# Attention's head: gates' sigmoid, first maximum and first exponential placed ahead of the output weights' split and the second query head in the orders of ScalarE, VectorE and GpSimd

## The diff under test

ScalarE rounds `wo` right after the fourth block's cast. After the last logits copy it loads the sigmoid's table, takes the sigmoid, and loads the exponential's table; the second query head's rounding (`start_block(3)`) follows the first slot's exponential. VectorE takes the first slot's maximum ahead of the sum of the gates. GpSimd takes the low part of `wo` in the first step's slot 8 (2 * TB) instead of before the first slot. All operations are otherwise the same; the two table loads, which ScalarE had before without being written, are now written.

```diff
@@ gpsimd: before the steps, and in the step @@
                     if i == 0:
                         pool_cut_weight(pl, "wv", 0)
-                pool_cut_weight(pl, "wo", 0)
 
                 def step(g, b, hk, first, last):
                     for s in range(SLOTS):
...
                             pl.wait_ge(s_gc, g)
+                        if first and s == 2 * TB:
+                            pool_cut_weight(pl, "wo", 0)
                         if s == WK_AT and b == NB - 1 and not last:
@@ scalar @@
+                OTHERS = {0: "wq", 2: "wv", 3: "wo"}
+
                 def other_weights(n):
-                    if n in (0, 2):
-                        act_cut_weight(act, "wv" if n else "wq", 0)
+                    if n in OTHERS:
+                        act_cut_weight(act, OTHERS[n], 0)
 
                 norm.act(act, logits, start_block, after_hi=other_weights)
-                start_block(len(START))
-                act_cut_weight(act, "wo", 0)
+                act.preload_act_table_set("sigmoid_and_others")
                 act.wait_ge(logits.s_t, 1)
                 act.activation(both[:, :, :], psum[4].rearrange("p (t g) -> p t g", t=NT), ACT.Sigmoid).then_inc(s_gs, 1)
+                act.preload_act_table_set("exp_and_others")
...
                         exps(g, s)
+                        if first and s == 0:
+                            start_block(len(START))
@@ vector @@
-                dve.wait_ge(s_gs, 1)
-                dve.tensor_tensor(gate[:, :, :], both[:, :, 0:H], both[:, :, H:2 * H], ALU.add).then_inc(s_gt, 1)
 
                 def step(g, b, hk, first, last):
                     for s in range(SLOTS):
                         maxima(g, s)
+                        if first and s == 0:
+                            dve.wait_ge(s_gs, 1)
+                            dve.tensor_tensor(gate[:, :, :], both[:, :, 0:H], both[:, :, H:2 * H], ALU.add).then_inc(s_gt, 1)
```

## The computation

```python
x = x + attn(layernorm(x))          # the second of six sublayers

def attn(hidden_states, Wq, Wk, Wv, Wo, Wkc, Wgslc, Wgswa):
    g_slc = sigmoid(hidden_states @ Wgslc.T)
    g_swa = sigmoid(hidden_states @ Wgswa.T)
    q, k = rope(hidden_states @ Wq.T), rope(hidden_states @ Wk.T)
    v = hidden_states @ Wv.T
    scores = where(causal, q @ k.T * D ** -0.5, -inf)
    a = softmax(scores) @ v
    g = g_slc + g_swa                # one gate per token and head
    return (g * a) @ Wo.T
```

## The kernel as it stood

| | |
|---|---|
| time, median of 3 runs | 2377.51 us (2372.89 to 2380.14) |
| profiled execution, its own time | 2372.04 us |
| its span, first to last instruction | 2370.3 us |
| TensorE matmul busy | 2153.3 us (91%) |
| VectorE busy | 1725.2 us (73%) |
| ScalarE busy | 1124.5 us (47%) |
| GpSimd busy | 1167.4 us (49%) |
| mean granted TensorE clock | 0.967 |

### Profiler output for the unedited kernel

One profiled execution on the slowest core, in us unless ns is written; L12 is line 12 of the kernel. 1 busy time (PEld: TensorE's weight loads), 2 busy tenths in 40 slices (PEclk: granted clock), 3 DMA queues, 4 the chain that ended last, 5 costly groups with the idle time before them and its releaser, 6 DMA issues. The chain is left out here.

```text
span 2370.3 us, 35560 instructions
## 1 busy us (share of the span) xinstructions
PE 2153.3 (91%) x11892; PEld 1645.8 (69%) x11892; DVE 1725.2 (73%) x3386; ACT 1124.5 (47%) x2208; POOL 1167.4 (49%) x1035
## 2 busy tenths in 40 slices
PE   7999879999999999999979999899797989968898
PEld 5787768888888888888867778678332434323687
DVE  6454367777776767677766553677999999999776
ACT  5333255555555555555534332331565555644431
POOL 2222265666565656566522222252178787867342
PEclk9999989999999999999989999999799999899999
DMA  3000110000000000000020000100110111110101
GB/s 112 1 1 1 35 30 1 4 12 4 8 4 13 10 2 1 1 1 1 2 76 1 1 1 1 31 25 1 49 36 32 36 37 36 32 36 27 36 21 36
DMA packets 35512, 46.94 MB, mean 20 GB/s; under 512 B 6833, under 2 KB 24497, under 8 KB 35330
## 3 DMA queue, kind: packets, MB, share of 16 engines
q1 hardware_dynamic: 35330, 44.65, 6.1%
HBM read 42.41 MB, written 2.23 MB: 19 GB/s over the span
## 5 line engine op out<-in xcount | busy, mean ns | idle before, releaser
L2246 POOL TENSOR_TENSOR mamba_state_times_C<-mamba_state,mamba_C_on_all 128x512 f32<-128x512 f32 x256 | 342.3, 1359 | 129.3 <-DVE mamba_state L2708 91.4
L1650 POOL TENSOR_SCALAR attn_prob<-attn_prob,attn_inv_row_sum,attn_step_gate 128x256 f32<-128x256 f32 (+7 forms) x256 | 211.7, 828 | 253.4 <-DVE attn_inv_row_sum L1974 251.1
L103 POOL TENSOR_TENSOR gffn_hiddenT_lo<-gffn_gate_up,gffn_hiddenT_hi 128x512 fp32r<-128x512 f32 x88 | 114.5, 1301 | 395.1 <-ACT gffn_hiddenT_hi L858 394.6
L1878 ACT CAST attn_probT_hi<-banks 128x512 fp32r<-128x512 f32 (+3 forms) x384 | 172.4, 484 | 236.4 <-PE banks L1767 236.4
L2318 PE MATMUL banks<-mamba_state_times_C,all_ident 128*128 128x512 f32 x512 | 267.5, 638 | 10.8 <-POOL mamba_state_times_C L2246 9.8
L2542 ACT ACTIVATE banks<-mamba_delta,mamba_A 128x512 f32<-128x512 f32 x244 | 168.0, 690 | 175.9 <-DVE mamba_state L2708 175.3
L103 DVE TENSOR_TENSOR attn_probT_lo<-banks,attn_probT_hi 128x512 fp32r<-128x512 f32 (+3 forms) x384 | 200.2, 549 | 58.7 <-ACT attn_probT_hi L1878 57.0
L1967 DVE TENSOR_REDUCE attn_row_max<-banks 128x1 f32<-128x256 f32 (+7 forms) x256 | 192.3, 751 | 66.1 <-PE banks L1758 65.7
L1870 ACT ACTIVATE attn_prob<-banks,attn_minus_max 128x256 f32<-128x256 f32 (+7 forms) x256 | 192.5, 752 | 38.9 <-DVE attn_minus_max L1969 38.6
L2318 PEld LDWEIGHTS banks<-mamba_state_times_C,all_ident 128*128 128x128 f32 x512 | 98.1, 200 | 146.4 <-issue 88.3
L107 PE MATMUL banks<-attn_probT_hi,attn_v_hi 128*128 128x256 f32 (+1 forms) x640 | 184.6, 288 | 15.5 <-DVE attn_probT_lo L103 15.5
(11 more groups left out here) (412 smaller groups left out, 6481.0 us busy)
## 6 DMA issues: line engine op xcount, KB each, us to landing
mamba_C_on_all<-mamba_C_rows SPq DMA_DIRECT2D x64, 256.0 KB, 3.2
rffn_w<-in_f_w SPq DMA_DIRECT2D x16, 256.0 KB, 2.8
gffn_raw_w<-in_f_gate_proj_w SPq DMA_DIRECT2D x2, 1408.0 KB, 6.7
gffn_raw_w<-in_f_up_proj_w SPq DMA_DIRECT2D x2, 1408.0 KB, 9.7
gffn_raw_w<-in_f_down_proj_w SPq DMA_DIRECT2D x2, 1408.0 KB, 7.1
all_x<-in_x SPq DMA_DIRECT2D x4, 512.0 KB, 11.2
attn_wq<-in_at_wq SPq DMA_DIRECT2D x4, 512.0 KB, 3.8
attn_wo<-in_at_wo SPq DMA_DIRECT2D x4, 512.0 KB, 3.9
```

The costliest lines, as they stand in the source:

```text
L103: return eng.tensor_tensor(lo, value, hi.bitcast(F32), ALU.subtract)
L1650: pl.tensor_scalar(pr, pr, rden[:, n:n + 1], step_gate[:, b, i, h:h + 1], ALU.mult, ALU.mult).then_inc(s_sp, 1)
L1878: act.copy(pT.hi[:, lo:lo + width, i % TB * P:(i % TB + 1) * P], turn[part % 2][:, 0:width * P].rearrange("p (j q) -> p j q", j=width)).th ...
L2246: pl.tensor_tensor(hc[:, g % HCR, :], h[:, g % HR, :], call[:, g // C % CB, :], ALU.mult).then_inc(s_hc, 1)
```

## Timing with the edit

About level: a run takes 0.30% less time than it did.

| | before | changed |
|---|---|---|
| time, median of 20 runs each | 2375.28 us (2366.98 to 2383.65) | 2369.55 us (2360.85 to 2376.64) |
| ratio to before | | 0.9970, interval 0.9960 to 0.9981 |
| span of the profiled execution | 2370.3 us | 2360.0 us |
| its mean granted TensorE clock | 0.967 | 0.971 |

The change makes the kernel faster by 5.7 us (0.24%) by the medians, and the ratio's interval runs from 0.19 to 0.40%, so it lies on both sides of the 0.3% that counts as "faster" here. The profiled execution of the changed kernel took 2361.73 us and is among the fastest of its 20 runs, so the two spans differ by more than the medians do.

The account below looks back on a forecast made before the run. TensorE was taken as the engine the rest follows where the change acts; 4.4 less about 0.5 us gave a gain near 4 us (0.17%). Likeliest time 2372.5 us, between 2368 and 2377.5 us; chance within 0.3%: 0.68.

Parts of the forecast that it names:

- Main cause: Before the third tile's scores: TensorE's 4.42 us idle vanishes, as the first exponential starts near 314.8 us instead of after 3.62 us of ScalarE waiting.
- The price of wo in slot 8: GpSimd in slot 8: wo's 2.34 us low part, against 1.77 us idle nearby, leaves some 0.6 us uncovered, not all reaching TensorE.
- The head start should last to the end: Attention's steps: paced by the engines in turn with no outside clock, so the gain near 4 us is kept to the end.
- near 4 us of the forecast: Whole kernel: 4.4 us of TensorE idle time removed less about 0.5 us given back, or 0.17%.

## Review

### Why the prediction was right in direction and range, and where its steps missed

**Main cause, as forecast.** The prediction said that TensorE's 4.42 us of waiting ahead of the third tile's scores would vanish, since ScalarE could take table load, sigmoid, table load and first exponential in the time that it sat waiting for the second query head. This happened: the exponential moved from 319.99 to 314.52 us (314.8 forecast), the idle time went from 4.42 us to none, and the third scores came 4.73 us earlier, counted from the turn of the gates' logits on TensorE. It is ScalarE's order that does it. With that order alone, and the work of GpSimd and VectorE left where it was, the kernel took 0.9977 of the time before (0.9963 to 0.9990), much like the whole change's 0.9970 (0.9960 to 0.9981). With that order alone undone, it took 1.0000 (0.9984 to 1.0017), and 2.76 us of the idle time were back; its one profile also shows the clock at 1.2 GHz from about 319 to 336 us, and the clock's part in that time was not separated.

**The price of wo in slot 8: above the forecast size, and by another way.** The prediction let 1.77 us of GpSimd's idle time nearby cover all but 0.6 us of the 2.34 us that wo's low part takes, and took off about 0.5 us. That idle time covered nothing: 1.67 us of it stayed, since it is a wait for VectorE. What cost time was VectorE: pushed back by wo, GpSimd's rotation product fell beside VectorE's, which took 1.55 us instead of 0.69, and TensorE's next wait for VectorE rose from 0.29 to 1.15 us, by 0.86 us. With wo back ahead of the first slot the wait was 0.29 us again. The Trainium skill, "GPSIMD Engine Reference", section "Key points", says that GpSimd shares its SBUF interfaces with VectorE and contends with VectorE instructions that have two SBUF inputs. VectorE's product is such an instruction (it reads the copied projection and the sine from SBUF), and the trace agrees with 1.55 against 0.69 us.

**The clock was not in the sum, and it acts on both sides.** The prediction treated TensorE's work as equally long before and after. Before, the granted clock was 1.2 GHz from 313.8 to 324.0 us, through the idle time and 3.5 us of work behind it; with the idle time gone it was back just after 317 us, and the work from the third scores to the first turn took 5.00 instead of 5.82 us. That this is the clock was shown by filling the idle time before with 13 useless matmuls: the third scores came no earlier, yet the same work then took 4.49 us, at 2.4 GHz. The Trainium skill, "TensorE: Matmul & The Clock Gate", section "What's actually happening", says that the throttled state is the default and that activity releases the throttle; the trace agrees in the release, with 0.50 at the end of the idle time before and 1.00 once the fillers ran, but here the clock had fallen 2.3 us ahead of the idle time, with TensorE busy. On the other side, the changed kernel's clock fell again from 330.9 to 334.3 us and gave back 1.59 us, and a second profile of it has the same fall; in neither profile of the kernel before did it fall there, though TensorE's wait just ahead of the place was 1.73 us in all of them. With the fillers, which took no wait away, the first of attention's 8 steps even ended 2.86 us earlier than before, about as much as with the change.

**"The head start should last to the end" did not hold inside the first step.** The prediction argued that the steps have no outside clock, so that what the head gains is kept. Of 5.55 us at the first turn of probabilities, 3.1 us were left at the second step, after 1.59 us for the clock and 0.86 us for the two products that met. The near 4 us of the forecast thus came from a sum in which a gain of 0.82 us and a loss of 1.59 us were both missing, and that the time fell within the range is in part luck.

**What stays open.** The medians differ by 5.7 us, with at least 4.5 us by the interval; 3.1 us of it are shown, in the first step. The rest lies later, where no instruction was changed. In attention's later steps undisturbed ones take 109.8 to 110.3 us in all profiles (the fourth, which takes 112.1 or more, aside) and single others 111.6 to 113.7. In the first pair of profiles the fifth step took 110.25 us after the change and 113.08 before, at granted clocks of 1.00 and 0.98. From the eighth step's gate copy to the end it took 1277.6 and 1276.8 us before, 1273.2 and 1273.5 us changed, and 1280.4 us with ScalarE's order alone, so the difference there does not follow the head start. The two profiled executions of the changed kernel took only 2361.7 and 2361.0 us against its median of 2369.55, so they show more of a difference than the medians have. Over the 20 runs the changed kernel's mean granted clock has a median of 0.967; 19 runs of the kernel before had 0.964. A straight line fitted to these 39 runs, an estimate, gives 1.65 us for each 0.001 of mean clock and about 2 us between the kernels at equal clock. Whether shifting the work by 3 us changes where the clock falls later, or the pattern merely came out so, was not settled.

### What to carry to other kernels

When one engine waits in order for a late input, look at what stands behind that wait: work that is ready earlier and that releases the engine setting the pace belongs in front of it. Here that one reordering alone took the kernel to 0.9977 of its time, and the whole change to 0.9970, with intervals that overlap. Work moved out of the way lands somewhere, and the thing to check there is less the idle time of its own engine than which operation of the engine beside it will now overlap. A wait on TensorE costs more than its length when the clock is low at its end (0.82 us more than the wait here), and a later fall can take it back (1.59 us); read the granted clock of the stretch behind it before summing.

### What the runs showed of the hardware

In the head of attention the granted clock fell at the same places in two profiles of each kernel. The changed kernel's falls came 2.5 and 19.6 us after the turn of the logits in both; the kernel before had its first 2.3 and 2.4 us after it. Kernels with another order had them elsewhere: with ScalarE's part alone the fall near 314 us was gone and one came at about 320.5 us, and with ScalarE's order undone one lasted from about 319 to 336 us with TensorE busy 11.89 of its last 12 us (one profile each, so that the order as the cause is not shown). Later the changed kernel's two profiles agree within 0.1 us in each of the steps two to seven, while the seventh step of the kernel before took 111.56 and 109.94 us. Runs of one kernel spread with their clock: those of the changed kernel with a mean of 0.971 took 2360.9 to 2361.7 us, the one at 0.963 took 2376.6 us.

A switch of ScalarE's tables cost 1.28 us and next to nothing beside it: the load of 311.31 us was followed by the sigmoid at 312.61, and the load of 313.22 by the exponential at 314.52 us. The Trainium skill, "ScalarE: Activation LUTs", section "What ACT_TABLE_LOAD costs", gives about 1283 ns for the load and about 2.66 us for a switch with its drain; the trace agrees on the load and shows 1.30 us for the whole switch here.
